# DMA transposes in place of TensorE transposes for activation tiles 8-31 and the softmax weights of steps 2-27, with the weight casts re-cut

### What is the reference?

```python
xn = layernorm(x)                              # x: (8, 4096, 1024)
# windows of 4 rows at stride 2, 8 heads of 128
q, k, v = split((xn @ w_qkv)[:, idx], 3)
attn = softmax(einsum('bnqhd,bnkhd->bnhqk', q, k) * C ** -0.5)
o = einsum('bnhqk,bnkhd->bnqhd', attn, v)
s = zeros(B, L, C).at[:, idx].add(o @ w_out + b_out)
# feed-forward with 4096 hidden units and 5 threshold steps
h = square(relu(einsum('bsd,fd->bsf', xn, W_fc)))
y = einsum('bsf,df->bsd', h, W_proj)           # then spikes of 5 steps, their mean, silu
out = x + s * silu(spike_mean(y))
```

### Which lines change?

Tiles 0 to 7 of `xn` are still transposed on TensorE. Tiles 8 to 31 are transposed by DMA from `xnb` straight into `xnT`, issued on SyncE's queue in step t - 9; three further small DMA transposes (tiles 8, 16 and 24) write the ring's copy of the head columns. The softmax weights of steps 2 to 27 go from `pw` to `pwT` by DMA on the same queue; those of steps 0, 1 and 28 to 32 stay on TensorE. VectorE's copies of tiles 8 to 31 and ScalarE's copies of 26 steps' weights fall away. TensorE's order within a step changes: the first two groups for q and k come first, then the attention output of the step before, then the other dense groups; the scores of the next step close the step. The stores of `xnT` move to GpSimd's queue. The casts become 32 pieces with 1024 columns in each destination row (2 KB); none is issued in step 0, and steps 1, 5, 9, ... 21 carry two. One filler group moves from step 29 to after the last step. The small transposes' waits follow.

```diff
...
-FILL = {28: 2, 29: 4, 30: 3, 31: 3, 32: 3}
+FILL = {28: 2, 29: 3, 30: 3, 31: 3, 32: 3}
+ON_PE = (0, 1, 28, 29, 30, 31, 32)
 EARLY = range(29, NA)
...
     for i in range(NA):
         s, j = i // 4, i % 4
-        now = [("v", i + 4, nh) for nh in range(2)] if i + 4 < NA else []
-        if s + 1 < NS:
-            now += [("qk", s + 1, 4 * j + h) for h in range(4)]
+        now = [("qk", s + 1, 4 * j + h) for h in range(4)] if s + 1 < NS else []
+        now += [("v", i + 4, nh) for nh in range(2)] if i + 4 < NA else []
         now += [("fc", 0, fc + k) for k in range(FILL.get(i, 0))]
...
         before.append(now)
         after.append([("o", i - 2, nh) for nh in range(2)] if i >= 2 else [])
-    last = [("fc", 0, fc)] + [("o", NT - 1, nh) for nh in range(2)]
-    rest = [("fc", 0, n) for n in range(fc + 1, 32)] + [("fc", s, n) for s in range(1, NS) for n in range(32)]
+    last = [("fc", 0, fc), ("fc", 0, fc + 1)] + [("o", NT - 1, nh) for nh in range(2)]
+    rest = [("fc", 0, n) for n in range(fc + 2, 32)] + [("fc", s, n) for s in range(1, NS) for n in range(32)]
     return first, before, after, last, rest
...
-def turn_xn(t):
-    return t + 1 if t < 8 else 2 * (t - 8) + 10
-def turn_p(i):
-    return 2 * i + 9 if i < 24 else 57 + (i - 24)
+def turned(t):
+    return (t - 8) // 2 + 1
+def by_pe(i):
+    return ON_PE.index(i) + 1
+def by_dma(i):
+    return len([n for n in range(i + 1) if n not in ON_PE and n % 2 == i % 2])
 def build_program():
...
-    d_c, d_bo, d_wo, d_fa, d_fb, d_cf, d_cp = (
-        sem("d_" + n) for n in ("c", "bo", "wo", "fa", "fb", "cf", "cp"))
+    d_c, d_bo, d_wo, d_td, d_fa, d_fb, d_cf, d_cp = (
+        sem("d_" + n) for n in ("c", "bo", "wo", "td", "fa", "fb", "cf", "cp"))
     d_x0 = [sem("d_x0%d" % n) for n in range(8)]
...
     d_x = [sem("d_x%d" % n) for n in range(3)]
     d_xs = [sem("d_xs%d" % n) for n in range(2)]
+    d_tx = [sem("d_tx%d" % n) for n in range(2)]
+    d_tp = [sem("d_tp%d" % n) for n in range(2)]
     d_st = [sem("d_st%d" % n) for n in range(2)]
     d_p = [sem("d_p%d" % n) for n in range(4)]
     d_xn = [sem("d_xn%d" % n) for n in range(2)]
...
     def tensor_engine(E):
+        def xn_ready(s):
+            if s < 2:
+                E.wait_ge(v_xt, 4 * s + 4)
+            else:
+                E.wait_ge(d_tx[0], 16 * turned(4 * s + 2))
+                E.wait_ge(d_tx[1], 16 * turned(4 * s + 3))
         def dense(g):
             n = DENSE_AT[g]
             kind, w, part = g
...
                         E.wait_ge(d_w[part // 4], 16)
                     if kc == 0 and part == 0:
-                        E.wait_ge(v_xt, 4 * w + 4)
+                        xn_ready(w)
                     base = 3 * C * kc + 128 * part
                     c0 = 512 * (w % 2)
                     mm = E.matmul(bank[:], A["wq"][:, base: base + 128], xnT[:, kc, c0: c0 + 512],
...
                         E.wait_ge(d_w[4 + part], 16)
                     if kc == 0 and part == 0:
-                        E.wait_ge(v_xt, 4 * super_of(w) + 4)
+                        xn_ready(super_of(w))
+                        if w % 8 == 0 and 8 <= w < 32:
+                            E.wait_ge(d_td, 16 * (w // 8))
                     base = 3 * C * kc + 2 * C + 512 * part
                     c0 = ring_col(w)
                     mm = E.matmul(bank[:], xnT[:, kc, c0: c0 + 128], A["wq"][:, base: base + 512],
...
                         E.wait_ge(d_xn[w % 2], 16 * (w // 2 + 1))
                     if kc == 0 and w == 0 and part in (0, 16):
-                        E.wait_ge(d_fa if part == 0 else d_fb, 64)
+                        E.wait_ge(d_fa, 128) if part == 0 else E.wait_ge(d_fb, 64)
                     w0 = 2048 * kc + 128 * (part % 16)
                     x0 = 4096 * (w % 2) + 512 * kc
                     mm = E.matmul(bank[:], A["fcA" if part < 16 else "fcB"][:, w0: w0 + 128],
...
         def turn_xn_tile(t):
             E.wait_ge(v_xn, t + 1)
-            if 1 <= t < 8:
+            if t >= 1:
                 E.wait_ge(v_xt, t)
-            elif t >= 8:
-                E.wait_ge(a_pt, t - 8 + 1)
             for c in range(8):
                 c0 = C * (t % 2) + 128 * c
                 mm = E.transpose(pT[:, 128 * c: 128 * (c + 1)], A["xnb"][:, c0: c0 + 128], eye)
...
         def turn_weights(i):
             E.wait_ge(v_pw, i + 1)
-            if i + 7 < NT:
-                E.wait_ge(v_xt, i + 8)
+            if i == 0:
+                E.wait_ge(v_xt, 8)
             else:
-                E.wait_ge(a_pt, i)
+                E.wait_ge(a_pt, by_pe(i) - 1)
             for h in range(NH):
...
         def attend(i):
-            E.wait_ge(a_pt, i + 1)
+            if i in ON_PE:
+                E.wait_ge(a_pt, by_pe(i))
+            else:
+                E.wait_ge(d_tp[i % 2], 16 * by_dma(i))
             E.wait_ge(a_d, evacuated(("v", i, 1)))
             if i > 0:
                 E.wait_ge(a_ot, i)
...
         scores(0)
         for i in range(NA):
-            for g in BEFORE[i]:
+            for g in BEFORE[i][:2]:
                 dense(g)
-            turn_weights(i)
+            if i > 0:
+                attend(i - 1)
+            for g in BEFORE[i][2:]:
+                dense(g)
+            if i in ON_PE:
+                turn_weights(i)
             if i + 1 in EARLY:
...
             for g in AFTER[i]:
                 dense(g)
-            if i + 8 < NT:
-                turn_xn_tile(i + 8)
-            attend(i)
             if i + 1 < NA and i + 1 not in EARLY:
                 scores(i + 1)
-        for g in LAST:
+        for g in LAST[:2]:
+            dense(g)
+        attend(NA - 1)
+        for g in LAST[2:]:
             dense(g)
         for s in range(NS):
...
         def take_xn(t):
-            E.wait_ge(p_t, turn_xn(t))
+            E.wait_ge(p_t, t + 1)
             E.activation(xnT[:, :, 128 * t: 128 * t + 128], pT[:].rearrange("p (k c) -> p k c", k=8),
                          AF.Copy).then_inc(v_xt, 1)
...
         def take_weights(i):
-            E.wait_ge(p_t, turn_p(i))
+            E.wait_ge(p_t, 8 + by_pe(i))
             if i >= 2:
                 E.wait_ge(p_o, i - 1)
             w0 = 1024 * (i % 2)
...
             if i in EARLY:
                 exps(i)
-            if i > 0:
-                take_output(i - 1)
-            if i not in EARLY:
+                evacuate(BEFORE[i][0])
+            else:
                 evacuate(BEFORE[i][0])
...
                     rstd(9)
                 exps(i)
-            for n, g in enumerate(BEFORE[i][0 if i in EARLY else 1:]):
-                if n == 4 and i + 10 < NT:
+            evacuate(BEFORE[i][1])
+            if i > 0:
+                take_output(i - 1)
+            for n, g in enumerate(BEFORE[i][2:]):
+                if n == 3 and i + 10 < NT:
                     rstd(i + 10)
                 evacuate(g)
-            take_weights(i)
+            if i in ON_PE:
+                take_weights(i)
+        evacuate(LAST[0])
+        evacuate(LAST[1])
         take_output(NA - 1)
-        for g in LAST:
-            if g[0] == "fc":
-                evacuate(g)
         def gate(tt):
             E.wait_ge(v_ac, 2 * tt + 2)
...
             mv = A["mv"][:, 4 * (t % 2): 4 * (t % 2) + 4]
             E.wait_ge(a_rs, t + 1)
-            if t >= 2:
-                E.wait_ge(p_t, turn_xn(t - 2))
+            if 2 <= t < 10:
+                E.wait_ge(p_t, t - 1)
+            elif t >= 10:
+                E.wait_ge(d_tx[t % 2], 16 * turned(t - 2))
+                if t % 8 == 2:
+                    E.wait_ge(d_td, 16 * (t // 8))
             E.tensor_scalar(A["xnb"][:, C * (t % 2): C * (t % 2) + C], x_tile(t),
...
         def take_xn(t):
-            s, j = t // 4, t % 4
-            E.wait_ge(p_t, turn_xn(t))
-            if s >= 2 and j == 0:
-                E.wait_ge(p_d, done_with(("v", 4 * (s - 1), 1)))
-                E.wait_ge(d_xs[s % 2], 16 * (s // 2))
+            E.wait_ge(p_t, t + 1)
             src = pT[:].rearrange("p (k c) -> p k c", k=8)
-            if s >= 2 and s % 2 == 0 and j == 0:
-                E.tensor_copy(xnT[:, :, 1024: 1024 + dup_width(s)], src[:, :, 0: dup_width(s)])
-            c0 = 512 * (s % 2) + 128 * j
-            E.tensor_copy(xnT[:, :, c0: c0 + 128], src).then_inc(v_xt, 1)
+            E.tensor_copy(xnT[:, :, 128 * t: 128 * t + 128], src).then_inc(v_xt, 1)
         def ring_heads(s):
...
             own(E.tensor_tensor(A["cp"][:], A["cg"][:, 0:64], A["cg"][:, 64:128], ALU.add))
             E.wait_ge(v_me, me[0])
-            if i > 0:
-                E.wait_ge(p_t, turn_p(i - 1))
+            if i - 1 in ON_PE:
+                E.wait_ge(p_t, 8 + by_pe(i - 1))
+            elif i > 0:
+                E.wait_ge(d_tp[(i - 1) % 2], 16 * by_dma(i - 1))
             E.tensor_tensor(
                 A["pw"][:].rearrange("p (h a b) -> p h a b", h=NH, b=8),
```

(99 more changed lines are left out.)

### What does the profiler show before the change?

One profiled execution on the slowest core, in us unless ns is written; L12 is line 12 of the kernel. 1 busy time (PEld: TensorE's weight loads), 2 busy tenths in 40 slices (PEclk: granted clock), 3 DMA queues, 4 the chain that ended last, 5 costly groups with the idle time before them and its releaser, 6 DMA issues.

```text
span 1442.1 us, 20384 instructions; the slowest of 8 cores (1438.9 to 1442.1 us)
## 1 busy us (share of the span) xinstructions
PE 1398.1 (97%) x7148; PEld 670.5 (46%) x7288; DVE 686.6 (48%) x1201; ACT 391.6 (27%) x659; POOL 33.2 (2%) x47
## 2 busy tenths in 40 slices
PE   7789999999999999999999999999999999999996
PEld 4345545555554555444444444444444444444443
DVE  2266656555653456254264255255255246245245
ACT  3243333343333333212202202302302301301300
POOL 1000000000000010000000000000000000000000
PEclk9899999999999999999999999999999999999998
DMA  9995453534334356232022023013013012012102
GB/s 168 206 199 131 90 117 81 117 89 104 103 67 85 99 169 202 91 102 74 1 90 87 1 69 107 1 67 110 1 66 104 7 58 92 26 37 73 37 23 80
DMA packets 51137, 123.58 MB, mean 86 GB/s; under 512 B 3680, under 2 KB 18144, under 8 KB 50016
## 3 DMA queue, kind: packets, MB, share of 16 engines
q1 hardware_dynamic: 32944, 84.54, 17.2%
q0 software_dynamic: 18096, 37.75, 14.9%
HBM read 113.89 MB, written 46.14 MB: 111 GB/s over the span
## 4 chain that ended last, share of the span: by engine, by line
PE 91%; DMA 4%; DVE 2%; issue 1%; ACT 0%; POOL 0%; DVEq 0%; SPq 0%; ACTq 0%; POOLq 0%
PE pD L287 31%; PE pO L393 15%; PE pS L393 15%; PE pD L269 13%; PE pD L296 8%; PE pD L278 7%; DMA wq<-w_qkv 3%; PE pT L330 1%; PE pS L319 1%; PE pO L341 1%; PE pT L308 1%; DMA xs<-x 0%; DVE xnT L544 0%; DVE pS L557 0%; DVE cc L559 0%
## 5 line engine op out<-in xcount | busy, mean ns | idle before, releaser
L416 ACT ACTIVATE hrl<-pD 128x512 bf16<-128x512 f32 x256 | 152.8, 597 | 347.6 <-PE pD L287 339.6
L615 DVE TENSOR_TENSOR hsb<-hrl 128x512 bf16<-128x512 bf16 x256 | 108.1, 425 | 292.1 <-ACT hrl L416 292.1
L269 PE MATMUL pD<-xnT,wq 128*128 128x512 bf16 x1010 | 225.2, 379 | 5.2 <-DMA wq<-w_qkv 2.3
L287 PE MATMUL pD<-xnc,fcA 128*128 128x512 bf16 x1004 | 222.1, 379 | 1.1
L287 PE MATMUL pD<-xnc,fcB 128*128 128x512 bf16 x1004 | 221.3, 379 | 1.1
L269 PEld LDWEIGHTS pD<-xnT,wq 128*128 128x128 bf16 x1024 | 100.0, 98 | 125.5 <-issue 5.5
L287 PEld LDWEIGHTS pD<-xnc,fcB 128*128 128x128 bf16 x1024 | 100.4, 98 | 120.7
L287 PEld LDWEIGHTS pD<-xnc,fcA 128*128 128x128 bf16 x1024 | 99.8, 98 | 119.8
L278 PE MATMUL pD<-wq,xnT 128*128 128x512 bf16 x509 | 121.2, 388 | 8.8 <-DMA wq<-w_qkv 6.4
L496 ACT ACTIVATE gsb<-acc 128x1024 bf16<-128x1024 bf16 x32 | 33.7, 1054 | 336.6 <-DVE acc L671 336.6
L393 PE MATMUL pS<-prB,hsb 128*128 128x512 bf16 x503 | 115.4, 379 | 0.5
(11 more groups left out here) (64 smaller groups left out, 889.5 us busy)
## 6 DMA issues: line engine op xcount, KB each, us to landing
xi<-x SPq DMA_DIRECT2D x32, 512.0 KB, 4.5
out<-xi SPq DMA_DIRECT2D x32, 512.0 KB, 3.0
xt<-x SPq DMA_DIRECT2D x24, 512.0 KB, 3.9
xn_sc<-xnT SPq DMA_DIRECT2D x8, 1024.0 KB, 6.6
st_sc<-stt SPq DMA_DIRECT2D x32, 256.0 KB, 2.3
wpr_sc<-w_projT POOLq DMA_DIRECT2D x16, 512.0 KB, 5.5
xnc<-xn_sc SPq DMA_DIRECT2D x8, 1024.0 KB, 8.0
sti<-st_sc SPq DMA_DIRECT2D x32, 256.0 KB, 4.7
```

The costliest lines, as they stand in the source:

```text
L269: mm = E.matmul(bank[:], A["wq"][:, base: base + 128], xnT[:, kc, c0: c0 + 512], start=(kc == 0), stop=(kc == 7))
L287: mm = E.matmul(bank[:], A["fcA" if part < 16 else "fcB"][:, w0: w0 + 128], A["xnc"][:, x0: x0 + 512], start=(kc == 0), stop=(kc == 7))
L416: E.activation(dst, pD[n % 3][:], AF.Relu if kind == "fc" else AF.Copy).then_inc(a_d, 1)
L615: E.tensor_tensor(A["hsb"][:, c0: c0 + 512], hr, hr, ALU.mult).then_inc(v_h, 1)
```

### How fast was the old version?

| | |
|---|---|
| time, median of 3 | 1445.32 us |
| the profiled execution | 1443.84 us, span 1442.1 us |
| TensorE matmul (PE) busy | 1398.1 us, 97% |
| VectorE, ScalarE busy | 48%, 27% |
| chain that ended last | PE 91%, DMA 4%, DVE 2% |
| 40 to 100 us: PE busy, DMA share | 47.89 of 60 us, 0.97 |
| 110 to 620 us: PE busy, DMA share, GB/s | 502.75 of 510 us, 0.44, 109 |
| granted clock in 110 to 620 us | 1.00 |
| GpSimd queue, SyncE queue | 37.75 MB and 84.54 MB; 14.9% and 17.2% of 16 engines' span |

### What did the forecast say?

TensorE was taken to set the pace, its matmuls busy 502.75 of 510 us from 110 to 620 us. 1445.3 - 22 (sets) - 2 (waits gone) + 2 (DMA waits) = 1423 us, range 1413 to 1450.

### Did it help?

Run time went down by 1.7%.

The changed kernel takes 1420.02 us (median; 1444.8 us for the kernel before in the same runs): the ratio is 0.9829, with a 95% interval of 0.9816 to 0.9842, or 25 us less. The profiled execution's span is 1419.6 us, against 1442.1 us before, 22.5 us less; its mean granted clock is 0.994 on that core, 0.993 before. Some executions, of the kernel before too, show two or more cores at a mean granted clock of 0.98 or less and take longer; leaving them out moves the medians given here by less than 0.5 us, except in one experiment, where the number is given without them.

A forecast was written before the change was run, and what follows sets the result against it.

The forecast's parts named there:

- The price of a set: TensorE, 50 sets of eight transposes removed: 0.45 us each by the timeline, not 0.61 us busy, so 22 us less.
- The waits: TensorE: some 2 us of 5.5 us waits ahead of tile transposes go; say 2 us of waits from added DMA come.
- The room of the weights: Weights ready at 336.4 us are needed only at about 349 us, after two groups of the next step: 12 us.
- The price of a DMA transpose: 53 DMA transposes added, no row prices one; plain moves of 256 and 512 KB land in 2.3 and 5.5 us.
- worst case: 256 KB transposes take several plain moves, queue behind casts: weights 3 us late in 26 steps, 1501 us; over 2% slower 0.15.

### Why the prediction held, and what it left out

The main cause of the 25 us is TensorE time: 50 sets of eight 128x128 transposes left an engine that was busy almost without a break, and each gave back 0.445 us, 22 us in all. A step (from the start of one step's scores to the next) took 15.60 us with two sets, 15.15 us with one and 14.71 us with none. With all transposes put back on TensorE, and everything else of the change kept, the kernel took 1448.3 us in place of 1420.0.

- **The price of a set.** The forecast took 0.45 us from one start to the next and not the 0.61 us that the busy column gives, so 22 us and not 30. Right: the profiled spans differ by 22.5 us. The medians differ by 25 us; the 3 us on top aren't attributed.
- **The waits.** The forecast let 2 us of waits for the shared PSUM tile go and 2 us of waits for DMA come. In the trace 3.0 us went there and 0.8 us for `xnT` copies; 2.0 us for weights, 1.3 us for the copy of the attention output and 0.9 us for the ring heads (VectorE's copies of the head columns) came: about the same balance, but with two terms on the coming side that the forecast hadn't named, so that it came out is partly luck. It missed that the new order of the step costs 4 us as long as the transposes stay on TensorE (1448.3 against 1444.6 us).
- **The room of the weights.** The forecast gave the weights 12 us between being written and being read; it is 11.4 us, and they land in 5.7 us in the median (3.1 us at the shortest, 12.2 us at the longest). With the DMA transposes left out, so that later matmuls read old data, the kernel took 1420.0 us, no less: right, they are hidden whole.
- **The price of a DMA transpose.** The forecast had no row for it, and as its worst case a transpose that takes several times a plain move. Transposes of 256 KB landed in 5.7 us where a plain store of 256 KB landed in 3.8 us in the same trace (the store goes to DRAM, the transpose doesn't): that was too much. The Trainium skill, "Advanced Engine Details and Errata", section on the X-Bar transpose, states that transposing DMAs are as fast as regular ones on this chip. The trace agrees roughly, not in full: 5.7 against 3.8 us, and 1.24 us against 0.33 us for the undisturbed issue on SyncE's queue.
- **The casts.** This is what the forecast left out: it gave the re-cut of the weight casts no term at all, and its 2 us of waits for DMA hold only because of that re-cut. With the old casts alone put back the kernel took 1436.0 us, 16 of the 25 us lost. With the old pace alone (two pieces in step 0 and in each of the three steps behind) it took 1428.6 us, with the old 4 KB rows alone 1433.5 us. The forecast's worst case, weights that queue behind casts, was therefore real, but it doesn't come as 3 us in each of 26 steps. It comes once, at the first weights that go by DMA (step 2), while the DMA engines are full: the issue of a transpose blocks SyncE's queue (14.27 us for a tile that nobody needs yet, 15.98 us for the weights themselves), the weights are late, TensorE stands up to 13.6 us, and then runs for at least 4 us at a granted clock of 0.50 (1.2 GHz). A core without this wait was as fast as in the changed kernel (1415.3 us, against 1434.1 us for the core that waited 13.6 us in the same execution). On the slowest core of the changed kernel the longest such block is 7.7 us, and the longest wait for weights 1.1 us.

Why casts with rows of 4 KB, in pieces of 1 MB, hold up transposes more than rows of 2 KB in pieces of 512 KB isn't shown by these traces; that they do is, with the same bytes in the same steps (1436.0 against 1428.6 us at the old pace). The Trainium skill, "DMA: Bandwidth & Descriptors", section on queues, rings and completion order, states that a DMA engine changes between queues only after a whole packet; by that larger packets from GpSimd's queue would delay SyncE's more. The profile counts fewer packets on GpSimd's queue for the same 46.14 MB with the 4 KB rows (20,272 against 21,360), which agrees in direction; how the engines shared their time among the queues was not measured.

### What carries over to other kernels?

Price work that leaves a pipelined TensorE by the distance of starts, not by the busy column: 0.445 against 0.61 us here. Work moved from a full engine to DMA is free only if its result has room and the transfers around it leave the queue moving; look for the issue instruction that takes long on the issuing engine, since everything behind it in that queue is late too, urgent or not. A landing time, which counts from the issue, doesn't show this. When a diff moves work to DMA and re-cuts other transfers at the same time, the second part may decide how much of the first part's gain is left: here 16 of 25 us.

### What did the runs show of the hardware?

- An issue can block. A DMA transpose took 1.24 us to be issued on SyncE when undisturbed, a plain DMA 0.33 us; beside 1 MB casts one took 15.98 us, beside 512 KB casts at the new pace 7.7 us at most on the slowest core.
- With 50 transposes of 256 KB (packets of under 512 bytes up from 5,376, in the run that leaves them out, to 58,176) the DMA share between 100 and 200 us rose from 0.60 to 0.98, while the moved bytes rose only from 127 to 157 GB/s.
- One wait of 13.6 us cost TensorE 3 us beyond itself: the granted clock was 0.50 behind it (1.2 GHz) and 1.00 again within 7.3 us of the wait's end.
